# Attention output turned by VectorE in 32 by 32 blocks and multiplied by GpSimd, with residuals shared by ScalarE and GpSimd

## The edit

VectorE turns O in blocks of 32 by 32 straight from PSUM into SBUF (OT) and takes the reciprocals of the sums there; GpSimd multiplies (On), and VectorE turns On back in the same blocks (OnT). ScalarE's copies of O and On, TensorE's six transposes a batch and the identity matrix are gone; the rows of Wf are permuted on the host to the new order. For batches 0 to 4 ScalarE copies the projection with its bias (out_sb) and GpSimd adds x; for batches 5 to 7 VectorE adds both, as before. The projections come at other places in the order, and low-rank products 1 and 2 earlier. Semaphores follow.

```diff
-            S_ORDER.append(("turn", _i - 1))
-        if _u == 2 and _i >= 2:
-            S_ORDER.append(("out", _i - 2))
+            S_ORDER.append(("out", _i - 1))
...
-    if _u == 0 and _i >= 2:
-        T_ORDER.append(("on", _i - 2))
...
-L_ORDER = [("out", 4), ("P", 0), ("turn", 5), ("P", 1), ("out", 5), ("turn", 6), ("P", 2), ("out", 6), ("turn", 7),
-           ("out", 7), ("P", 3)]
+L_ORDER = [("P", 0), ("P", 1), ("out", 5), ("P", 2), ("out", 6), ("out", 7), ("P", 3)]
...
-            for b in range(1, B):
-                split_max(b)
+
+            def divide(i):
+                pool.wait_ge(rden_done, i + 1)
+                wait(pool, ont_done, i)
+                pool.tensor_tensor(
+                    On[:, :].rearrange("p (n c d) -> p n c d", c=2, d=HD),
+                    OT[:, :].rearrange("p (n u) -> p n u", u=32)[:, :, 0:16].rearrange("p n (c d) -> p n c d", c=2),
+                    rden[:, :].rearrange("p (n c o) -> p n c o", c=2, o=1).broadcast_to([128, 2 * NT * 4, 2, HD]),
+                    ALU.mult).then_inc(on_done, 1)
+
+            def add_x(i):
+                pool.wait_ge(out_taken, i + 1)
+                pool.tensor_tensor(x1[:, i * SEQ:(i + 1) * SEQ], out_sb[i % 2][:, :], xT[:, i * SEQ:(i + 1) * SEQ],
+                                   ALU.add).then_inc(x1_done, 1)
+
+            for i in range(B):
+                if i + 1 < B:
+                    split_max(i + 1)
+                if i >= 1:
+                    divide(i - 1)
+                if 1 <= i < 6:
+                    add_x(i - 1)
+            divide(B - 1)
...
-            def take_o(i):
-
-                act.wait_ge(pv_done, UNITS * (i + 1))
-                wait(act, on_done, i)
-                nc.scalar.activation(OS[:, :], O_ps, ACT.Copy).then_inc(o_taken, 1)
-
-            def take_ont(i):
-                n = T_AT["on", i]
-                act.wait_ge(t_done, n + 1)
-                wait(act, x1_done, i)
-                nc.scalar.activation(OnT[:, :], T_ps[n % 3][:, 0:SEQ], ACT.Copy).then_inc(ont_taken, 1)
+            def take_out(i):
+                act.wait_ge(s_done, S_AT["out", i] + 1)
+                wait(act, x1_done, i - 1)
+                nc.scalar.activation(out_sb[i % 2][:, :], s_bank(("out", i))[:, 0:SEQ], ACT.Identity, bias=A("bf"))\
+                    .then_inc(out_taken, 1)
...
-                if u == 1 and i >= 1:
-                    take_o(i - 1)
                 if u == 2 and i + 1 < B:
                     take_max(i + 1)
-                if u == 0 and i >= 2:
-                    take_ont(i - 2)
+                if u == 3 and 1 <= i < 6:
+                    take_out(i - 1)
...
-            def last_ont(i):
-                act.wait_ge(last_on, i - (B - 3))
-                act.wait_ge(x1_done, i)
-                nc.scalar.activation(OnT[:, :], T_ps[2][:, 0:SEQ], ACT.Copy).then_inc(ont_taken, 1)
-
-            last_ont(B - 2)
-            take_o(B - 1)
...
-            def normalise(i, ps):
-
-                src = ps.rearrange("p (n u) -> p n u", u=32)
-                rd = rden[:, :].rearrange("p (n a) -> p n a", a=2)
-                nc.vector.reciprocal(rd, src[:, :, 16:32:HD]).then_inc(rden_done, 1)
-                dve.wait_ge(rden_done, i + 1)
-                wait(dve, ont_taken, i)
-                nc.vector.tensor_tensor(
-                    On[:, :, :].rearrange("p t (n a d) -> p (t n) a d", a=2, d=HD),
-                    src[:, :, 0:16].rearrange("p n (a d) -> p n a d", a=2),
-                    rden[:, :].rearrange("p (n a o) -> p n a o", a=2, o=1).broadcast_to([128, 2 * NT * 4, 2, HD]),
-                    ALU.mult).then_inc(on_done, 1)
+            def normalise(i):
+
+
+                dve.wait_ge(pv_done, UNITS * (i + 1))
+                wait(dve, on_done, i)
+                nc.vector.transpose(OT[:, :].rearrange("p (q h u) -> p h q u", h=2, u=32),
+                                    O_ps.rearrange("p (h q u) -> p h q u", h=2, u=32)).then_inc(o_taken, 1)
+                dve.wait_ge(o_taken, i + 1)
+                src = OT[:, :].rearrange("p (n u) -> p n u", u=32)
+                nc.vector.reciprocal(rden[:, :].rearrange("p (n c) -> p n c", c=2), src[:, :, 16:32:HD])\
+                    .then_inc(rden_done, 1)
+
+            def turn_back(i):
+                dve.wait_ge(on_done, i + 1)
+                nc.vector.transpose(OnT[:, :], On[:, :]).then_inc(ont_done, 1)
...
-                    if u == 3 and i >= 1:
-                        dve.wait_ge(s_done, S_AT["turn", i - 1] + 1)
-                        normalise(i - 1, s_bank(("turn", i - 1))[:, 0:512])
-                    if u == 2 and i >= 2:
-                        dve.wait_ge(s_done, S_AT["out", i - 2] + 1)
-                        residual(i - 2, s_bank(("out", i - 2))[:, 0:SEQ])
-                elif m == S_LAST + 1:
-                    residual(4, late(("out", 4))[:, 0:SEQ])
+                if u == 1 and i >= 1:
+                    normalise(i - 1)
+                if u == 2 and i >= 1:
+                    turn_back(i - 1)
+                if m == S_LAST + 1:
                     take_p(0)
                 elif m == S_LAST + 2:
-                    normalise(5, late(("turn", 5)))
+                    take_p(1)
+                    residual(5, late(("out", 5))[:, 0:SEQ])
                 elif m == S_LAST + 3:
-                    take_p(1)
-                elif m == S_LAST + 6:
-                    residual(5, late(("out", 5))[:, 0:SEQ])
+                    take_p(2)
                 elif m == S_LAST + 7:
-                    normalise(6, late(("turn", 6)))
-                elif m == S_LAST + 8:
-                    take_p(2)
+                    residual(6, late(("out", 6))[:, 0:SEQ])
...
-            residual(6, late(("out", 6))[:, 0:SEQ])
-            normalise(7, late(("turn", 7)))
+            normalise(7)
+            turn_back(7)
+            residual(7, late(("out", 7))[:, 0:SEQ])
+            take_p(3)
             take_q(0)
-            residual(7, late(("out", 7))[:, 0:SEQ])
             finish(0)
-            take_p(3)
...
-            def turn_o(i, ps):
-                pe.wait_ge(o_taken, i + 1)
-                for h in range(2):
-                    for t in range(NT):
-                        last = nc.tensor.transpose(ps[:, (2 * t + h) * 128:(2 * t + h + 1) * 128],
-                                                   OS[:, h * SEQ + t * 128:h * SEQ + (t + 1) * 128], A("ident"))
-                return last
-
-            def turn_on(i, ps):
-                pe.wait_ge(on_done, i + 1)
-                for t in range(NT):
-                    last = nc.tensor.transpose(ps[:, t * 128:(t + 1) * 128], On[:, t, :], A("ident"))
-                return last
-
             def out_project(i, ps):
-                pe.wait_ge(ont_taken, i + 1)
+                pe.wait_ge(ont_done, i + 1)
...
-                if m < S_LAST:
-                    if u == 3 and i >= 1:
-                        s_free(("turn", i - 1))
-                        turn_o(i - 1, s_bank(("turn", i - 1))[:, 0:512]).then_inc(s_done, 1)
-                    if u == 2 and i >= 2:
-                        s_free(("out", i - 2))
-                        out_project(i - 2, s_bank(("out", i - 2))[:, 0:SEQ]).then_inc(s_done, 1)
+                if u == 3 and 1 <= i < 6:
+                    s_free(("out", i - 1))
+                    out_project(i - 1, s_bank(("out", i - 1))[:, 0:SEQ]).then_inc(s_done, 1)
                 if u == 2 and i + 1 < B:
                     turn_max(i + 1)
-                if u == 0 and i >= 2:
-                    x = ("on", i - 2)
-                    t_free(x)
-                    turn_on(i - 2, T_ps[T_AT[x] % 3]).then_inc(t_done, 1)
                 if m == S_LAST + 1:
-                    out_project(4, late(("out", 4))[:, 0:SEQ]).then_inc(late_done, 1)
                     low_rank(0)
                 if m == S_LAST + 2:
-                    turn_o(5, late(("turn", 5))).then_inc(late_done, 1)
+                    low_rank(1)
+                    out_project(5, late(("out", 5))[:, 0:SEQ]).then_inc(late_done, 1)
                 if m == S_LAST + 3:
-                    low_rank(1)
-                if m == S_LAST + 6:
-                    out_project(5, late(("out", 5))[:, 0:SEQ]).then_inc(late_done, 1)
+                    low_rank(2)
                 if m == S_LAST + 7:
-                    turn_o(6, late(("turn", 6))).then_inc(late_done, 1)
+                    out_project(6, late(("out", 6))[:, 0:SEQ]).then_inc(late_done, 1)
                 if m == S_LAST + 8:
-                    low_rank(2)
                     ff_up(0, 0)
                     ff_up(0, 1)
 
             pv(7, 2)
-            t_read(T_ORDER[T_LAST2])
-            turn_on(6, T_ps[2]).then_inc(last_on, 1)
             pv(7, 3)
             pv(7, 4)
-            out_project(6, late(("out", 6))[:, 0:SEQ]).then_inc(late_done, 1)
             ff_up(0, 2)
             ff_up(0, 3)
```

(55 more changed lines are left out.)

## The program it belongs to

```python
up, gate = x @ wu[e].T + bu[e], x @ wg[e].T + bg[e]
c = (silu(up) * gate) @ wd[e].T + bd[e]
q, k, v = heads(c @ Wq + bq), heads(c @ Wk + bk), heads(c @ Wv + bv)      # [B, 16, 256, 8]
attn = softmax(q @ k.T / sqrt(8) + bias)                                   # [B, 16, 256, 256]
out = (attn @ v).reshape(B, 256, 128) @ Wf + bf
x = x + out
P = (x @ W_base.T + b_base + 2 * lora(x, cond_8)) @ U1                     # lora: 8 experts, rank 16
x = x + gelu(P @ V1 + b1) @ U2 @ V2 + b2                                   # 32 -> 512 -> 32 -> 128
```

## The kernel as it stood

| | |
|---|---|
| Time, median of 3 runs (range) | 152.79 us (152.68 to 152.97) |
| Profiled execution: its own time, span | 152.81 us, 150.9 us |
| TensorE matmuls busy | 132.1 us (88%) |
| VectorE busy | 89.4 us (59%) |
| ScalarE busy | 89.6 us (59%) |
| GpSimd busy | 40.4 us (27%) |
| Chain that ended last | PE 72%, DVE 17%, DMA 4%, ACT 2% |

### Profiler output for the unedited kernel

One profiled execution on the slowest core, in us unless ns is written; L12 is line 12 of the kernel. 1 busy time (PEld: TensorE's weight loads), 2 busy tenths in 40 slices (PEclk: granted clock), 3 DMA queues, 4 the chain that ended last, 5 costly groups with the idle time before them and its releaser, 6 DMA issues.

```text
span 150.9 us, 5550 instructions
## 1 busy us (share of the span) xinstructions
PE 132.1 (88%) x2380; PEld 86.6 (57%) x2380; DVE 89.4 (59%) x154; ACT 89.6 (59%) x175; POOL 40.4 (27%) x77
## 2 busy tenths in 40 slices
PE   6779999989886957899899798997999999999770
PEld 2357788667554655667667486674766554342110
DVE  1046644696977698889777887878734141244331
ACT  3044586626383277786858677685876885864500
POOL 8970763664283563010202001020100000000000
PEclk9999999999999999999999999999999999999996
DMA  3999845996740000532606135000000000001111
GB/s 80 319 354 268 321 110 139 258 206 167 178 106 4 7 4 9 119 97 67 152 11 171 51 78 135 9 4 4 4 9 7 0 4 0 0 0 69 74 69 69
DMA packets 15352, 14.09 MB, mean 93 GB/s; under 512 B 1248, under 2 KB 13024, under 8 KB 15200
## 3 DMA queue, kind: packets, MB, share of 16 engines
q1 hardware_dynamic: 14896, 12.75, 31.1%
q10 hardware_dynamic: 432, 0.99, 2.0%
HBM read 6.26 MB, written 1.05 MB: 48 GB/s over the span
## 4 chain that ended last, share of the span: by engine, by line
PE 72%; DVE 17%; DMA 4%; ACT 2%; issue 2%; SPq 1%
PE bank L853 11%; PE pair L750 6%; PE pair L760 5%; PE bank L760 5%; DVE mx L524 5%; PE pair L645 5%; PE bank L664 5%; DVE mx L533 4%; PE pair L938 3%; PE bank L679 3%; PE bank L750 3%; PE bank L959 3%; PE bank L673 3%; PE bank L655 3%; PE bank L949 3%; PE pair L892 3%
## 5 line engine op out<-in xcount | busy, mean ns | idle before, releaser
L418 ACT ACTIVATE PB<-bank 128x512 f32<-128x512 f32 x80 | 43.4, 594 | 16.4 <-PE bank L760 15.7
L750 PE MATMUL pair<-cb 64*64 64x128 bf16 (+1 forms) x192 | 18.9, 246 | 9.3 <-DVE mx L535 3.6
L760 PE MATMUL pair<-stack 62*64 62x64 bf16 (+3 forms) x512 | 25.6, 229 | 0.0
L760 PE MATMUL bank<-stack 64*64 64x64 bf16 (+3 forms) x512 | 25.3, 229 | 0.0
L853 PE MATMUL bank<-PB,vaug 128*32 128x64 f32 (+3 forms) x512 | 24.0, 305 | 0.0
L528 DVE TENSOR_REDUCE mx<-pair 128x4 f32<-128x1024 f32 x16 | 19.6, 1222 | 2.3 <-PE pair L760 2.3
L750 PE MATMUL bank<-cb 64*64 64x128 bf16 (+1 forms) x192 | 19.5, 246 | 0.1
L760 PEld LDWEIGHTS pair<-stack 62*64 62x64 bf16 x512 | 18.9, 106 | 0.0
L760 PEld LDWEIGHTS bank<-stack 64*64 64x64 bf16 x512 | 18.2, 106 | 0.0
L533 DVE TENSOR_REDUCE mx<-pair 128x4 f32<-128x768 f32 x16 | 15.3, 956 | 4.9 <-PE pair L760 4.2
L750 PEld LDWEIGHTS pair<-cb 64*64 64x64 bf16 x192 | 8.8, 105 | 16.3 <-issue 5.4
(11 more groups left out here) (87 smaller groups left out, 215.2 us busy)
## 6 DMA issues: line engine op xcount, KB each, us to landing
stack<-parts SPq DMA_DIRECT2D x48, 128.0 KB, 3.1
wexp<-in_wexp_dram SPq DMA_DIRECT2D x7, 386.5 KB, 5.9
out_dram<-Y SPq DMA_DIRECT2D x4, 256.0 KB, 2.5
xT<-in_xT_dram ACTq DMA_DIRECT2D x2, 256.0 KB, 4.4
stack<-in_qc_dram SPq DMA_DIRECT2D x4, 128.0 KB, 3.6
stack<-in_kc_dram SPq DMA_DIRECT2D x4, 128.0 KB, 3.7
xT<-in_xT_dram SPq DMA_DIRECT2D x1, 512.0 KB, 6.8
pf<-in_pf_dram SPq DMA_DIRECT2D x1, 455.0 KB, 5.9
```

The lines of the kernel that those rows point to most:

```text
L418: nc.scalar.activation(PB[kind][1 - k][:, :], T_ps[n % 3], ACT.Exp).then_inc(t_taken, 1)
L750: nc.tensor.matmul(out, C("twice", rows)[:, 64 * c:64 * c + 64], tri.rearrange("p (n s) -> p n s", n=1).broadcast_to([64, 2 * blocks, 64]) ...
L760: return nc.tensor.matmul(ps[64 * c:64 * c + 64, at:at + 64 * w], s[rows, head, x, 64 * block:64 * block + 64], s[rows, head, 1 - x, seen] ...
```

## On the chip

New time over old: 0.9662, so faster.

The changed kernel takes 147.51 us (median of 10 executions), the kernel before 152.83 us (10 executions). The ratio is 0.9662, with a 95% interval of 0.963 to 0.9695: 3.4% faster. The ratio leaves out one execution of the changed kernel (149.93 us, mean granted clock 0.971), so it is not quite the quotient of the medians. The profiled span went from 150.9 to 145.4 us.

A forecast was written before the change was run, and what follows sets the result against it. Steady batches were taken as bound by waits for score-unit reductions, late stages by a gapless TensorE. Gains of 1.8 us steady and 2.3 us late sum to 4.1 us, giving 148.7 us, range 146.0 to 151.8.

The forecast's parts named there:

- steady term: Batches of the steady stage: period falls to about 8.9 us, 0.35 us a batch, 1.8 us over five batches.
- Neither engine is full in a steady batch, and a reduction ends the wait: Steady batch of 9.26 us: TensorE busy 8.42, VectorE 7.40 us; waits end with a score unit's maximum, a 1.30 us reduction.
- Block transposes cost as much as a copy: VectorE's two new transposes: taken at a PSUM copy's rate, 0.69 us for 512 columns, so about 0.7 and 0.4 us.
- the slower outcome: Block transpose at half a copy's rate: VectorE's chain 1.1 us longer a batch, about 155 us; chance of slower 0.10.
- VectorE's chain of reduction, transpose, reciprocal, reduction, turn back, reduction bounds the new period: Steady batch: VectorE must run this sequence before the fifth score unit may start, making the period about 8.9 us.
- TensorE's 0.96 us gives only 0.35 back: Steady batch: six transposes leave TensorE, 0.59 us for O and 0.37 us for On, but the period gains only 0.35 us.
- Five steady batches gain: Steady stage: the gain of 0.35 us a batch was counted over five batches, 1.8 us.
- Late: 3.2 us of TensorE's time less 0.9 us, 2.3 us: Late stages: transposes of batches 5 to 7 and one of batch 4 leave TensorE's full path, 3.2 us; 0.9 us given back.
- the forecast detour through GpSimd: Before the last output projection: GpSimd's detour, one of two reasons for giving back 0.9 us late.
- the exponentials, the other reason given for the 0.9 us: Late stages: exponentials become the bound once low-rank products move ahead of them; shares the 0.9 us given back.
- Residuals to ScalarE and GpSimd: VectorE loses a multiply and five residuals but gains two transposes, so its load hardly changes; no separate time given.

## Afterwards

### Why the forecast of a faster kernel held, and its steady term was too small

The forecast was 148.7 us (146.0 to 151.8), as 1.8 us from the steady batches and 2.3 us from the late ones. Measured are 147.51 us, down from 152.83: 5.3 us where 4.1 were forecast. By the spans, the steady part gave 3.0 us and the late part 2.5 us.

The main cause: in the steady stage, where each batch makes five score units and VectorE reduces them to maxima, the change takes one of two insertions (the turned O; the projection stays) out of the rotation of the two PSUM tiles that hold the units. With an insertion between them, a unit falls on the same tile as the unit before it, and waits for that one's whole reduction of 1.30 us. With an empty place put back there, and no other work, the changed kernel takes 150.86 us, 3.3 us more, and the period of a batch goes from 8.43 to 9.16 us while TensorE is busy only 7.49 us of it. About 0.5 us of the 3.3 fall on a first batch in which the kernel before had no second insertion; 2.9 us stand for what was removed. The transposes' own time comes second: as idle work of the five steady batches they cost 1.9 us (149.38 us), as idle work of the last three 1.3 us (148.85 us).

Place and steady transposes together cost more than the change gained (153.68 us). The start-to-start distances of VectorE's reductions over one steady batch, counted in the kernel's order of steps, show why:

| reductions | before | changed | empty place back | steady transposes back | both back |
|---|---|---|---|---|---|
| fourth to fifth | 2.20 | 2.17 | 2.20 | 2.17 | 2.33 |
| fifth to first | 1.37 | 1.36 | 1.36 | 1.36 | 1.36 |
| first to second | 1.62 | 1.26 | 1.26 | 1.62 | 1.63 |
| second to third | 1.81 | 2.15 | 2.15 | 2.16 | 2.15 |
| third to fourth | 2.26 | 1.49 | 2.19 | 1.49 | 2.18 |
| period, us | 9.26 | 8.43 | 9.16 | 8.80 | 9.65 |

The change gains 0.77 us where the place went (third to fourth) and 0.36 us where the two transposes of On went (first to second), and each comes back in the run that puts it back (0.70 and 0.36 us). The four transposes of O, between the fourth and the fifth, gave at most 0.03 us. Between the second and the third the change costs 0.34 us: there VectorE now does the block transpose and the reciprocal. That part is read from the two traces; no run takes it away. The second, the third and the next fourth reduction of the kernel before, in VectorE's timeline (in brackets its idle time, and what ended it):

```profile
90.58 1.23 DVE L528 TENSOR_REDUCE mx<-pair 128x4 f32<-128x1024 f32 x1 [0.34 <-PE pair L760]
92.39 0.96 DVE L533 TENSOR_REDUCE mx<-pair 128x4 f32<-128x768 f32 x1 [0.58 <-PE pair L760]
...
94.65 1.29 DVE L524 TENSOR_REDUCE mx<-pair 128x4 f32<-128x512 f32 x2 [0.57 <-PE pair L760]
```

**Neither engine is full in a steady batch, and a reduction ends the wait: right.** With four of six transposes of each batch left out of the kernel before, TensorE's busy time in a batch fell by 0.44 us and the period by 0.11 us, from 9.26 to 9.15 us (151.43 us in all).

**Block transposes cost as much as a copy: right.** 0.71 us for 512 columns, 0.44 us for 256, against 0.7 and 0.4 us assumed; the slower outcome (about 155 us) hung on half that rate. Its own sum was a little off: 1.1 us more a batch less the 0.35 us gain is 3.75 us over five batches, not 3.5. The Trainium skill, Vector Engine (DVE) Microarchitecture Reference, section 3.8, says that the 32 by 32 array turns blocks at one element per cycle per lane; the trace agrees in so far as the block transpose keeps the pace of a copy, 0.71 us beside 0.69 us at the same size.

**VectorE's chain of reduction, transpose, reciprocal, reduction, turn back, reduction bounds the new period: right in its form, wrong in its size.** The step that failed is the sum "about 8.9 us". The period is 8.43 us, so a batch gives 0.82 us and not 0.35 us. The trace names the chain as forecast. Laid end to end at the forecast's durations (four reductions of 1.30 us, with the one ahead of them, and 0.7, 0.35 and 0.4 us) it is 6.65 us. VectorE's timeline of the changed kernel shows that the operations run closer:

```profile
80.37 1.23 DVE L527 TENSOR_REDUCE mx<-pair 128x4 f32<-128x1024 f32 x1
81.51 0.71 DVE L546 STREAM_TRANSPOSE OT<-bank 128x512 f32<-128x512 f32 x1
82.25 0.35 DVE L550 RECIPROCAL rden<-OT 128x32 f32<-128x32 f32 x1
82.52 0.90 DVE L532 TENSOR_REDUCE mx<-pair 128x4 f32<-128x768 f32 x1
```

Each record that need not wait for the one before starts 0.08 to 0.09 us before that one's end (80.37 + 1.23 = 81.60, next start 81.51; 82.25 + 0.35 = 82.60, next start 82.52). From the first reduction at 79.11 us to the end of the last at 85.28 us the chain is 6.17 us, 0.48 us less than laid end to end, plus TensorE's 2.27 us: 8.44 us. The kernel before showed this already: its reductions of 1.29 us are followed by a reciprocal 1.20 us after their start.

**"TensorE's 0.96 us gives only 0.35 back": a wrong account of where the gain comes from.** The forecast named the place that goes but gave it no price, and booked the steady gain as what is left of six transposes. Of their 0.96 us only 0.36 to 0.37 us counted in the steady stage; the place gave 0.7 to 0.77 us, and VectorE's new work took 0.34 us back.

**Five steady batches gain: wrong.** Four periods lie between the five; the first batch gained nothing (its fourth reduction starts 0.27 us later). In the kernel before the projections and the transposes of On begin one batch later, so this batch had no second insertion and no transposes of On to lose, but it pays for VectorE's new work: second to third reduction 2.16 us instead of 1.81. With the right period this is 4 x 0.82 - 0.27 = 3.0 us, against 1.8 us forecast.

**Late: 3.2 us of TensorE's time less 0.9 us, 2.3 us; measured 2.5 us: right in size, the transposes' part shown only by half.** The six put back ahead of each of the last three projections cost 1.3 us. In a row they hold the chain for 0.66 to 0.81 us and not 0.96 us. They filled TensorE's waits of 0.22 and 0.49 us ahead of the last two projections, and these two then hold the chain for 0.43 us each instead of 0.67 us. The two waits are the forecast detour through GpSimd (before the last projection, from the reciprocal's start to the end of the turn back, 123.01 to 124.56 us). For the exponentials, the other reason given for the 0.9 us, TensorE waits once, 0.50 us (at 116.74 us). The waits come to 1.2 us, but the chain of the kernel before also had an exponential there (0.60 us), so how much is new isn't shown. The other 1.2 us is argued, not shown: separate groups cost 0.59 + 0.37 us, about 0.2 us more a batch than in a row; one more pair of transposes, of batch 4, is gone (0.37 us); how much the earlier low-rank products added was not tried. That 3.2 less 0.9 us comes so near to 2.5 us is therefore not a proof of either term.

**Residuals to ScalarE and GpSimd: the forecast gave them no term, and they have none.** With the residuals of batches 0 to 4 back on VectorE the kernel takes 147.17 us, with the same period of 8.43 us: VectorE has 0.91 us of idle time behind its fourth reduction and the residual of 0.46 us fits in.

### What to carry to other kernels

Where PSUM tiles rotate among producers, count the places as well as the work: an insertion that costs little can make the unit behind it wait for a whole read-out. Look for it as two idle stretches one behind the other: in the kernel before TensorE waits 0.55 us for the third reduction, and then VectorE 0.57 us for the fourth unit's scores. The releaser of the first is the reader of the tile. Then move the insertion to where its place is free, or out of the rotation. And lay a chain of an engine's operations out by start-to-start times from the timeline, not by record lengths; groups of small matmuls likewise, where one costs 0.26 us and each further one, up to four, 0.11 us.

An exchange of work between engines is worth nothing where the relieved one is idle at that point of its cycle. The Trainium skill, Trainium Kernel Development and Optimization, Key Constraints, says that GpSimd can't access PSUM. No run here tries it; with it, the residual's way over GpSimd needs ScalarE's copy first (0.47 us), and the two together brought nothing here.

### What the runs showed of the hardware that was not expected

TensorE's transposes of 128 by 128 fp32 hold the chain for 0.26 us alone, 0.37 us in twos, 0.59 us in fours and 0.66 to 0.81 us in sixes at a granted clock of 1.00 (the full level, 2.4 GHz): about 0.1 us each behind a start of some 0.15 us. Leaving three of four out thus saved 0.33 us, not 0.44.

Consecutive operations of VectorE that don't depend on each other overlap by about 0.08 us in their records, block transposes among them; one that waits for the result of the one before (the reciprocal) starts 0.03 us after its end (81.51 + 0.71 = 82.22, start 82.25).
